# The tanh of a convolved projection kept in the PSUM bank that the convolution read

### What is the reference?

```python
mixed = jnp.concatenate([q.reshape(B, S, -1), k.reshape(B, S, -1), v.reshape(B, S, -1)], -1)
xp = jnp.pad(mixed, ((0, 0), (KCONV - 1, 0), (0, 0)))
conv = sum((xp[:, j:j + S, :] * conv_weight[:, j] for j in range(KCONV)))
mixed = jax.nn.silu(conv)
...
core = _chunk_gated_delta_rule(q, k, v, g, beta)
x = core * jax.nn.silu(z.astype(jnp.float32))
```

### What was edited?

ScalarE writes the tanh into the bank of ring A instead of an SBUF buffer. The product reads it there, and it is the product that now frees the bank, where it was the last step of the convolution. A semaphore `conv_done` tells ScalarE that y is complete. The products of tiles 6 and 7 move ahead of the sums of squares on VectorE, and the tanh of these tiles, and of tiles 2 and 3, move up on ScalarE. The gate's tanh keeps the SBUF buffers and has them to itself.

```diff
@@ by_token (TensorE)
-                    pe.wait_ge(s["act_done"], h * 8 + j + 2)
+                    drained_from_a(pe, h, VJ if first else QKJ, j % 4)
@@ half_tanh (ScalarE)
-                drained_from_a(a, h, QKJ if j < 4 else VJ, j % 4)
-                a.wait_ge(s["act_done"], h * 8 + (j - 1 if j > 1 else 0) + 1)
-                a.activation(th[:, j % 2], y_of(h, j), ACT.Tanh, scale=0.5).then_inc(s["tanh_done"], 1)
+                a.wait_ge(s["conv_done"], h * 8 + j + 1)
+                a.activation(ring_a[j % 4][:], y_of(h, j), ACT.Tanh, scale=0.5).then_inc(s["tanh_done"], 1)
@@ body (ScalarE)
                 if more:
+                    half_tanh(n + 1, 6)
+                    half_tanh(n + 1, 7)
                     squares(n + 1)
                 merge(n, 3)
                 merge(n, 5)
-                if more:
-                    half_tanh(n + 1, 6)
-                    half_tanh(n + 1, 7)
...
                     decays(n + 2, 1)
+                    half_tanh(n + 2, 2)
+                    half_tanh(n + 2, 3)
                 if more:
                     v_by_token(n + 1)
-                if most:
-                    half_tanh(n + 2, 2)
-                    half_tanh(n + 2, 3)
@@ conv (VectorE)
-                        t.then_inc(drained_a[j % 4], 1)
+                        t.then_inc(s["conv_done"], 1)
@@ silu (VectorE)
-                d.scalar_tensor_tensor(y_of(h, j), th[:, j % 2], 1.0, y_of(h, j), ALU.add, ALU.mult
-                                       ).then_inc(s["act_done"], 1)
+                d.scalar_tensor_tensor(y_of(h, j), ring_a[j % 4][:], 1.0, y_of(h, j), ALU.add, ALU.mult
+                                       ).then_inc(drained_a[j % 4], 1)
@@ body (VectorE)
                     silu(n + 1, 4)
                     silu(n + 1, 5)
+                    silu(n + 1, 6)
+                    silu(n + 1, 7)
                     square_sums(n + 1)
                 merge(n, 4)
                 if more:
                     n_of(n + 1)
                     a_of(n + 1, 1 - parity)
-                    silu(n + 1, 6)
-                    silu(n + 1, 7)
```

More of the change, by code:

```diff
@@ L225, in build @@
             "filled_a", "filled_b", "pro_filled", "pro_dve", "pro_act", "pro_pool", "gates_ready",
-            "tap_done", "tanh_done", "act_done", "sq_done", "ss_done", "k_sq_done", "k_inv_done", "src_done", "sums_read", "v_ready",
+            "tap_done", "conv_done", "tanh_done", "sq_done", "ss_done", "k_sq_done", "k_inv_done", "src_done", "sums_read", "v_ready",
             "z_tanh", "masked", "exp_done", "dec_scaled", "nmat_done", "n_ready", "base_done",
@@ L870, in half_tanh, with z_tanh @@
             def half_tanh(h, j):
-                drained_from_a(a, h, QKJ if j < 4 else VJ, j % 4)
-                a.wait_ge(s["act_done"], h * 8 + (j - 1 if j > 1 else 0) + 1)
-                a.activation(th[:, j % 2], y_of(h, j), ACT.Tanh, scale=0.5).then_inc(s["tanh_done"], 1)
-            def z_tanh(h, g, more):
+                a.wait_ge(s["conv_done"], h * 8 + j + 1)
+                a.activation(ring_a[j % 4][:], y_of(h, j), ACT.Tanh, scale=0.5).then_inc(s["tanh_done"], 1)
+            def z_tanh(h, g):
                 filled_a(a, h, ZJ, g)
@@ L879, in z_tanh @@
                     drained_from_a(a, h, ZJ, g - 2)
-                else:
-                    a.wait_ge(s["act_done"], (h + (1 if more else 0)) * 8 + 9)
+                elif h:
+                    drained_from_a(a, h - 1, ZJ, g + 2)
                 a.activation(th[:, g % 2], ring_a[g][:], ACT.Tanh, scale=0.5).then_inc(s["z_tanh"], 1)
@@ L986, in body @@
                 recur(n, 0)
-                z_tanh(n, 0, more)
-                z_tanh(n, 1, more)
+                z_tanh(n, 0)
+                z_tanh(n, 1)
                 recur(n, 1)
-                z_tanh(n, 2, more)
-                z_tanh(n, 3, more)
+                z_tanh(n, 2)
+                z_tanh(n, 3)
                 recur(n, 2)
@@ L1052, in _ @@
         def _(d):
-            for name in ("act_done", "ss_done", "ss2_done"):
+            for name in ("ss_done", "ss2_done"):
                 d.sem_inc(s[name])
```

### What does the profiler show before the change?

One profiled execution on the slowest core, in us unless ns is written; L12 is line 12 of the kernel. 1 busy time (PEld: TensorE's weight loads), 2 busy tenths in 40 slices (PEclk: granted clock), 3 DMA queues, 4 the chain that ended last, 5 costly groups with the idle time before them and its releaser, 6 DMA issues.

```text
span 1611.2 us, 23573 instructions
## 1 busy us (share of the span) xinstructions
PE 1383.8 (86%) x8184; PEld 1091.9 (68%) x8184; DVE 1245.8 (77%) x2519; ACT 718.2 (45%) x1598; POOL 622.0 (39%) x472
## 2 busy tenths in 40 slices
PE   3649898989999998989898989899998999884995
PEld 2328686867777776868686768687777768773553
DVE  4677888788897979797979787888879797555656
ACT  1424554546363545464545555463646364340110
POOL 2154435263535353544544452626352534321000
PEclk8779999999999999999999999999999999996998
DMA  1122101111111111111111011111111110110010
GB/s 35 46 53 55 18 23 47 24 47 27 40 34 40 33 40 34 40 34 40 34 39 23 20 43 24 46 27 40 34 40 34 40 27 8 27 50 16 26 33 26
DMA packets 173266, 55.11 MB, mean 34 GB/s; under 512 B 108288, under 2 KB 173056, under 8 KB 173152
## 3 DMA queue, kind: packets, MB, share of 16 engines
q1 hardware_dynamic: 173152, 53.62, 13.9%
HBM read 46.11 MB, written 7.47 MB: 33 GB/s over the span
## 4 chain that ended last, share of the span: by engine, by line
DVE 46%; PE 42%; ACT 5%; issue 3%; POOL 3%; DMA 0%; POOLq 0%; DVEq 0%; ACTq 0%
DVE yv L1125 8%; DVE prod L1189 7%; PE bank L653 5%; PE bank L748 5%; PE bank L819 4%; DVE yqk L1135 4%; DVE yv L1135 4%; PE bank L618 4%; DVE yqk L1125 4%; PE bank L687 4%; PE bank L673 3%; DVE attn L1172 3%; DVE ublk L1192 2%; PE bank L704 2%; DVE ss_out L1269 2%
## 5 line engine op out<-in xcount | busy, mean ns | idle before, releaser
L1125 DVE SCALAR_TENSOR_TENSOR yqk<-bank,convT,yqk 128x511 f32<-128x511 f32 (+2 forms) x192 | 140.7, 746 | 15.0 <-ACT yqk L867 10.5
L1125 DVE SCALAR_TENSOR_TENSOR yv<-bank,convT,yv 128x511 f32<-128x511 f32 (+2 forms) x192 | 140.7, 746 | 11.3 <-ACT yv L867 6.8
L748 PE MATMUL bank<-Wo,T 128*128 128x256 f32 x512 | 140.4, 435 | 7.1 <-ACT T L963 6.1
L519 POOL TENSOR_TENSOR Xm<-Xm,gz 128x512 f32<-128x512 f32 x64 | 86.0, 1353 | 151.1 <-DVE Xm L1244 146.1
L1189 DVE TENSOR_TENSOR prod<-ublk,nblk 128x4 f32<-128x4 f32 (+6 forms) x224 | 133.3, 595 | 6.2
L642 PE MATMUL bank<-xnT,Wqk 128*128 128x512 f32 x256 | 124.5, 614 | 13.2 <-DMA Wqk<-L_attn_W_qkvz_dram 7.6
L748 PEld LDWEIGHTS bank<-Wo,T 128*128 128x128 f32 x512 | 110.6, 222 | 33.1 <-issue 9.7
L509 POOL TENSOR_TENSOR n<-nmat,merge 128x512 f32<-128x512 f32 x64 | 85.9, 1379 | 118.8 <-DVE nmat L1172 118.8
L653 PE MATMUL bank<-Wz,xnT 128*128 128x256 f32 x512 | 121.9, 381 | 0.0
L642 PE MATMUL bank<-xnT,Wv 128*128 128x512 f32 x256 | 118.8, 598 | 0.3 <-DVE yqk L1125 0.2
L486 POOL TENSOR_TENSOR v<-v,k_norm 128x2048 f32<-128x2048 f32 x16 | 57.6, 3603 | 148.2 <-ACT v L902 148.2
(11 more groups left out here) (177 smaller groups left out, 3266.7 us busy)
## 6 DMA issues: line engine op xcount, KB each, us to landing
dec<-decay_rows SPq DMA_DIRECT2D x32, 512.0 KB, 5.5
Wqk<-L_attn_W_qkvz_dram SPq DMA_DIRECT2D x16, 256.0 KB, 2.9
Wv<-L_attn_W_qkvz_dram SPq DMA_DIRECT2D x16, 256.0 KB, 6.1
UT<-inv_blocks SPq DMA_DIRECT2D x256, 16.0 KB, 2.0
Wz<-L_attn_W_qkvz_dram SPq DMA_DIRECT2D x16, 256.0 KB, 3.4
Wo<-L_attn_W_out_dram SPq DMA_DIRECT2D x16, 256.0 KB, 3.7
attn<-_attn_hidden_states_dram SPq DMA_DIRECT2D x2, 1024.0 KB, 5.5
raw_blocks<-nmat SPq DMA_DIRECT2D x128, 16.0 KB, 1.7
```

The costliest lines, as they stand in the source:

```text
L519: po.tensor_tensor(core[:, ms], core[:, ms], gz[:, ms], ALU.mult).then_inc(s["x_gated"], 1)
L748: mm = pe.matmul(ring_b[OUTJ[k] % 4][:, i * 256:(i + 1) * 256], xT[:, 4 * g + 2 * i + r], Wo[:, r], start=(r == 0), stop=(r == R - 1))
L1125: t = d.scalar_tensor_tensor(y_of(h, j)[:, back:], ring_a[j % 4][:, 0:S - back], tap_of(TAPS - 1 - back, h, j), y_of(h, j)[:, back:], ALU. ...
```

### How fast was the old version?

| what | us |
|---|---|
| median of 3 runs | 1614.77 |
| the profiled execution, its own time | 1613.16 |
| its span in the profile | 1611.2 |
| TensorE busy | 1383.8 (86%) |
| VectorE busy | 1245.8 (77%) |
| ScalarE busy | 718.2 (45%) |
| GpSimd busy | 622.0 (39%) |

### What was expected?

TensorE and VectorE were taken to alternate in pacing a head, about 85 us each. Net 2.4 + 2.6 - 2.2 = 2.8 us per head, 39 us in 14 heads, less some 4 us slack: 1650 us, range 1620 to 1664.

### Faster or slower?

Change in run time: +3.0%.

The changed kernel takes 1663.38 us (median of four runs, 1661.11 to 1666.62) where the kernel before takes 1614.76: a ratio of 1.0303, with a 95% interval of 1.0282 to 1.0325. That is 48.6 us slower, about 3.2 us for each of the 15 heads that are prepared while another is solved. The forecast was 1650 us, in a range of 1620 to 1664.

The account below looks back on a forecast made before the run.

Parts of the forecast that it names:

- The stall at the v transposes: Last two banks' v transposes wait for products 2 and 3 behind the sums into acc, ending at 717.4, not 714.99: 2.4 us.
- The stall at the q/k transposes: q/k transposes wait for products 4 to 7 behind the last convolution, ending at 735.4 instead of 732.79: 2.6 us.
- The gain ahead of the local product: TensorE's 2.19 us wait ahead of L715 should go, as the stretched pair at 751.35 moves ahead of the gram products.
- Slack at the merges: At TensorE's merges: some 4 us in all taken off the forecast loss for slack.
- The products at 0.68 us: VectorE's products, with one operand in PSUM, always take 0.68 us, where single ones stretch to 3.86 us while GpSimd works.
- the stretched pair beside a full TensorE: VectorE's stretched pair of products after 716 us sits beside a full TensorE and returns little.
- The other side: TensorE absorbs both holds, leaving only the 2.2 us gain per head over 15 heads: about 1582 us; chance of faster 0.14.

### Why the prediction held, and which of its terms was too small

The main cause of the 48.6 us is that a PSUM bank of the ring passes on only after VectorE's product of y by (tanh + 1), where the last step of the convolution released it before. TensorE is full in that part of a head and now stands still ahead of both groups of transposes, those of v and those of q and k; behind the second wait it also runs at its lower clock for a few microseconds in most heads. With the new order kept, and only the tanh put back to SBUF and the bank released by the convolution again, the kernel took 1597.21 us against 1663.38. With the tanh in SBUF and the bank still held it took 1663.29 us. So the hold costs 66 us, the new order gains 17 (1614.3 to 1597.2, together with four SBUF buffers for the tanh in place of two), and with the bank held the tanh's place is worth nothing that can be measured.

One head of each kernel, from TensorE's timeline (us, by starts; the first stretch from the end of the second half of the output product), and the mean of the 14 heads of the changed kernel that do both groups of transposes:

| TensorE, from ... to ... | before | changed | changed, mean of 14 | bank released early |
|---|---|---|---|---|
| output product's end to the v projection (v transposes) | 1.58 | 3.72 | 3.85 | 1.59 |
| v projection to the q/k transposes | 15.76 | 17.91 | 18.10 | 15.76 |
| q/k transposes to the next merge (L616) | 2.04 | 3.21 | 3.04 | 2.04 |
| that merge to the one after (L618) | 4.15 | 3.94 | 4.07 | 5.35 |
| L618 to the first solve (L704) | 13.88 | 13.81 | 13.83 | 13.88 |
| first solve to the local product (L715) | 5.06 | 2.70 | 2.93 | 2.70 |

The rows of the kernel before:

```profile
708.11 5.14 PE L748 MATMUL bank<-Wo,T 128*128 128x256 f32 x16
...
714.83 3.60 PE L642 MATMUL bank<-xnT,Wv 128*128 128x512 f32 x8
...
732.63 3.74 PE L616 MATMUL bank<-T,dec 128*128 128x128 f32 x32
736.78 3.81 PE L618 MATMUL bank<-U,Xm 128*128 128x128 f32 x32 [0.41 <-ACT Xm L923]
...
750.66 1.13 PE L704 MATMUL bank<-v,U 128*128 128x128 f32 x8 [0.67 <-ACT U L923]
```

The sums are 42.47, 45.29, 45.82 and 41.32 us. The mean head of the changed kernel is 3.35 us longer, 47 us over 14 heads, which is nearly all of the 48.6 us; the 14 heads of the kernel before have the same mean as the one read.

- **The stall at the v transposes** was forecast at 2.4 us a head, because the products of tiles 2 and 3, which now release two of the banks, stand behind VectorE's two sums into acc (the sums of the output). It is 3.72 - 1.58 = 2.14 us, 2.27 us as a mean. With those two products put ahead of the sums the kernel took 1632.5 us.
- **The stall at the q/k transposes** was forecast at 2.6 us: four products behind the last convolution and a quarter of the transposes at their usual 2.20 us. This is the term that was too small. TensorE starts the transposes 2.15 us late and then needs another 1.17 us for them, 3.3 us in all, because they ran at a granted clock of 0.59 and took 3.42 us. The step that failed is that the matmuls behind a stall keep their durations. In the one head of the 14 whose clock stayed at 1.00 they need 0.24 us more instead of 1.17 (2.28 us to the merge), so the wait itself was sized well, 2.4 us. In the other 13 heads it takes 7.04 to 7.34 us from the start of the transposes to L618, against 5.86 us in that one: 17 us in all, for which the prediction had nothing. With two of the four products moved ahead of the last convolutions the clock fell there in no head, and the kernel took 1630.2 us.
- **The gain ahead of the local product** was forecast at 2.2 us, the wait of 2.19 us that went; it is 5.06 - 2.70 = 2.36 us in 12 of the 14 heads (in the other two the clock falls there). It comes from moving the products of tiles 6 and 7 ahead of the gram products: the kernel that releases the bank early has it as well.
- **Slack at the merges**, of which 4 us in all were taken off, is there, and more of it: 4.15 - 3.57 = 0.58 us a head at full clock, of which the fallen clock takes most back (4.15 - 3.94 = 0.21 us in the head of the table). The copies on ScalarE are late by the new order alone (a wait of 1.61 us ahead of L618 with the bank released early, 0.41 before), and the hold of TensorE covers that.
- **How near 1650 us came is in part luck.** At full clock the measured terms make 2.1 + 2.4 - 2.36 - 0.58 = 1.6 us a head, some 22 us in all, where the prediction had 35. The fallen clock adds some 26 us by estimate: the 17 us above, and the same reading of the three heads where it falls behind the v transposes and of the two where it falls at the solve. The terms that were put somewhat too high covered half of the one that was left out. The measured 1663.38 us lies 0.6 us under the upper end of the range.
- **The products at 0.68 us** came out, 677 to 692 ns where single ones had taken up to 3862. But that one operand lies in PSUM is not shown to be the reason: with the tanh in SBUF and the bank held the longest took 717 ns, and in both kernels the products no longer run beside GpSimd (one of 128 does, at the end of an instruction of it). The prediction said that the stretched pair beside a full TensorE would return little, and that held: from the v projection to the q/k transposes TensorE takes 15.76 us in the kernel before, where the pair takes 4.46 us, and 15.76 with the bank released early, where in the head read it takes 1.29.
- **The other side** was to be 1582 us, if TensorE absorbed both holds. It did not. Releasing the bank early takes both holds away and gives 1597.21 us; ScalarE's late copies, 5.35 - 4.15 = 1.20 us a head, are about the difference.

### What carries over to other kernels?

A buffer in a ring has two prices: the time of the instruction that uses it, and the time that the next user in the ring waits. Before holding one longer, look up who takes it next, whether that engine is full there, and what stands in the releasing engine's list ahead of the release; here one pair of sums and four products stood there, on an engine that had idled a little earlier. What stands behind a new wait on TensorE need not keep its duration either: here the clock fell behind it, and cost by estimate about as much as the waits did net of the gains. And VectorE's instructions that were stretched beside a full TensorE were no gain to win, however much busy time they showed.

### What did the runs show of the hardware?

Short waits can cost more than themselves. In the changed kernel TensorE waits 1.98 us ahead of the q/k transposes in each of the 14 heads, 18 us after waits of 1.1 to 2.4 us at the v transposes, and in 13 of them the granted clock then falls to its lower level for a part of the transposes and of the merge behind them. With the products of tiles 2 and 3 ahead of the sums into acc the wait at the q/k transposes is the same, the waits at the v transposes are shorter (0 to 1.3 us), and the clock falls there in four of 14. The length of one wait alone does not decide it, and what does is not settled by these runs. The mean granted clock of the whole span is 0.952 in the kernel before and 0.931 in the changed one.

The fall can also come behind the v transposes: in three of 14 heads of the changed kernel, and in five of 14 with the bank held and the tanh in SBUF, as in this stretch of the latter:

```profile
738.50:742.00 3.50, 3.44 (x10) 2.43 (x11) 0.61 (x2) 1.20 (x2) 0.58 (x1) 0.51 0.03 8
```

There the second half of the v transposes took 1.97 us and the projection 4.43, against 1.25 and 3.60 in the head of the changed kernel, and the q/k transposes ran at full clock. A page of the Trainium skill, "TensorE: Matmul & The Clock Gate", section "What's actually happening", says that the array runs at one of two clocks, 1.2 or 2.4 GHz, by how busy it has been. The trace agrees: the granted clock is 1.00 where TensorE is full and 0.51 in this stretch, near the lower level.

The stretched products stand beside GpSimd's work. In the kernel before, the pair that takes 4.46 us instead of 1.28 starts 0.29 us behind GpSimd's scaling of v:

```profile
716.04 3.60 POOL L486 TENSOR_TENSOR v<-v,k_norm 128x2048 f32<-128x2048 f32 x1 [8.92 <-ACT v L902]
716.33 4.46 DVE L1135 SCALAR_TENSOR_TENSOR yqk<-th,yqk 128x512 f32<-128x512 f32 x2 [0.84 <-ACT th L874]
```

With the tanh in SBUF and the bank released early, the product has these durations:

```profile
L1134 DVE SCALAR_TENSOR_TENSOR yqk<-th,yqk x64: 681/686/4108, 55.2 to 1301.0; 128x512 f32<-128x512 f32 x64
```

Four of the 64 take 4.1 us, and each of them starts 0.04 us behind the same scaling of v. The page "SBUF — State Buffer" of the Trainium skill, section "SBUF: two separate sides", says that a VectorE instruction with two SBUF inputs and a GpSimd instruction that reads SBUF shut each other out for a whole instruction. The trace agrees in size: GpSimd's scaling of v takes 3.60 us, of which 3.31 are left when the stretched product of the kernel before starts, and the longest stretched product there is 3862 - 683 = 3179 ns over the median. What a product with one operand in PSUM does beside such an instruction no run here shows: with the tanh in PSUM none runs beside the scaling of v.
